# One load of expert numbers per chunk, and a new order of work on every engine

**Profiler page.** The page is one execution under the profiler, slowest core; times in us unless marked ns, Lnnn a source line. Parts: engine busy times, 40 slices in busy tenths (PEclk is TensorE's granted clock), DMA queues, the critical chain, the costliest instruction groups (busy, mean ns, idle before and its releaser), DMA issues.

```text
span 240.0 us, 5975 instructions
## 1 busy us (share of the span) xinstructions
PE 205.5 (86%) x1754; PEld 144.1 (60%) x1754; DVE 170.8 (71%) x616; ACT 157.9 (66%) x421; POOL 141.8 (59%) x165
## 2 busy tenths in 40 slices
...
GB/s 144 226 281 264 295 43 4 1 3 3 1 0 36 47 33 140 18 97 113 113 132 146 191 79 113 180 194 146 135 174 203 168 133 103 113 66 22 16 54 44
DMA packets 31630, 25.63 MB, mean 107 GB/s; under 512 B 3016, under 2 KB 29040, under 8 KB 31600
## 3 DMA queue, kind: packets, MB, share of 16 engines
...
## 4 chain that ended last, share of the span: by engine, by line
PE 53%; DVE 16%; issue 13%; DMA 7%; ACT 6%; POOL 3%; SPq 0%; DVEq 0%; ACTq 0%; POOLq 0%
PE ps L1179 7%; PE ps L1159 6%; PE ps L1168 5%; DMA gg<-gs_slots,dest 4%; PE ps L1238 3%; PE ps L1240 3%; PE ps L1239 3%; PE ps L1221 2%; PE ps L1305 2%; DVE w_nat L979 2%; PE ps L1076 2%; PE ps L1068 2%; DVE ssub L810 2%; PE ps L1189 2%; PE ps L1121 2%
## 5 line engine op out<-in xcount | busy, mean ns | idle before, releaser
L537 POOL TENSOR_TENSOR kbd<-kk,headmask 128x512 f32<-128x512 f32 x32 | 40.1, 1274 | 8.2 <-ACT kk L612 7.0
L559 POOL DMA_INDIRECT gg<-gs_slots,dest x32 | 31.2, 975 | 21.6 <-DMA gs_slots<-w_nat 9.3
L548 POOL DMA_INDIRECT xs_slots<-xnB,dest x32 | 31.3, 979 | 20.8 <-DVE dest L955 11.9
L668 ACT ACTIVATE th<-ps 128x256 f32<-128x256 f32 x53 | 20.1, 382 | 16.7 <-PE ps L1240 15.0
L1238 PE MATMUL ps<-w,xsT 128*128 x53 | 21.1, 399 | 11.2 <-DVE w_nat L979 5.4
L979 DVE SCALAR_TENSOR_TENSOR w_nat<-th,ps 128x256 f32<-128x256 f32 x53 | 21.6, 412 | 8.4 <-ACT th L668 8.0
L804 DVE TENSOR_REDUCE mx<-ps 128x8 f32<-128x512 f32 x32 | 21.5, 681 | 7.9 <-PE ps L1159 7.8
L639 ACT ACTIVATE pT<-ps 128x512 f32<-128x512 f32 x32 | 19.0, 595 | 7.2 <-PE ps L1168 6.0
L1179 PEld LDWEIGHTS ps<-vx,pT 128*64 128x64 f32 x512 | 16.9, 137 | 8.9 <-issue 4.3
L810 DVE TENSOR_TENSOR ssub<-ps,mx 128x512 f32<-128x512 f32 x32 | 21.3, 679 | 0.3 <-issue 0.2
L1168 PE MATMUL ps<-ident,prob 128*128 128x128 f32 x128 | 20.6, 285 | 0.8 <-ACT pT L639 0.7
...
## 6 DMA issues: line engine op xcount, KB each, us to landing
...
xs_slots<-xnB,dest POOLq DMA_INDIRECT x32, 2.3
```

Source lines behind the costliest of these rows:

```text
L537: pool.tensor_tensor(kbd[:, i % 2, n, :, :], spread(kk[:, i, 0, bass.ts(n, SEQ)].unsqueeze(1), 1, HPR), headmask[:, :, :], ALU.mult).then_ ...
L548: pool.indirect_dma_start(xs_dram[c % XREG][:, :], bass.IndirectOffsetOnAxis(ap=dest[:, c, k, u:u + 1], axis=0), xn["B"][:, i % XSBUF, t, ...
L559: pool.indirect_dma_start(gg[:, t % 2, k, :], None, gs_dram[c][:, :], bass.IndirectOffsetOnAxis(ap=dest[:, c, k, u:u + 1], axis=0)).then_i ...
```

**Timings so far.**

- time, median of 3: 240.86 us (240.75 to 242.33)
- profiled execution: its own time / its span: 242.06 us / 240.0 us
- TensorE busy, granted clock: 205.5 us (86%), 0.941
- VectorE busy: 170.8 us (71%)
- ScalarE busy: 157.9 us (66%)
- GpSimd busy: 141.8 us (59%)
- chain that ended last: TensorE 53%, VectorE 16%, issue 13%, DMA 7%, ScalarE 6%, GpSimd 3%

**Task.**

```python
x = x + L0_xattn(layernorm(x), ctx, Wq, Wk, Wv, Wo, bo)          # 16 heads, softmax(q k) v
x = x + L0_ffn(layernorm(x), Wg, W1, b1, Wo, bo)                 # top 2 of 8 experts
x = x + L1_xattn(ctx, layernorm(x), Wq)                          # 1 head, causal
x = x + L1_ffn(layernorm(x), W_r, W_k, W_v, mu_r, mu_k)

# L0_ffn
gate = softmax(x @ Wg.T);  val, idx = top_k(gate, 2);  val = val / (val.sum(-1) + 1e-9)
for e in range(8):
    a, b = split(x @ W1[e].T + b1[e], 2)
    out = out + ((a * sigmoid(b)) @ Wo.T + bo) * comb[..., e]
```

**Patch.** Before, TensorE loads the expert numbers of a chunk into 8 registers, anew ahead of each eighth slot: 8 loads in all. After, a step of its own (`E_reg`) loads all numbers of a chunk at once into registers of that chunk: 3 loads in all, of 19, 19 and 15 numbers. The orders of all engines and the turns of three PSUM banks are new. The arithmetic and the number of every other operation stay the same.

```diff
@@ PE_ORDER, the places around the experts
-    N0.0 S1.6 O1.5 T0.6 Y1.5 E0.0 B_T.3 E1.0 N1.0 B_gate.3 E2.0 B_T.4 E3.0 B_gate.4 S0.7 N2.0 B_T.5 E4.0 B_gate.5
...
-    V2.6 V3.6 E14.0 E15.0 T0.7 E16.0 E17.0 O1.6 F_v.7 Y1.6 T1.7 E18.0 V0.7 V1.7 T2.7 O0.7 T3.7 Y0.7 V2.7 V3.7 O1.7
-    Y1.7 B_T.6 B_gate.6 N0.1 G0.0 E0.1 B_T.7 E1.1 B_gate.7 H0.0 N1.1 E2.1 G1.0 E3.1 N2.1 H1.0 E4.1 E5.1 G0.1 B_pos.2
+    T3.4 Y0.4 F_q.7 V2.4 V3.4 T0.5 F_v.5 O1.4 E_reg.0 Y1.4 T1.5 B_T.3 S0.6 B_gate.3 T2.5 V0.5 V1.5 F_ctx.7 T3.5 O0.5
...
+    V0.7 V1.7 E7.0 T3.7 E8.0 O0.7 N3.0 E9.0 Y0.7 E_reg.1 E10.0 E11.0 V2.7 V3.7 E12.0 N4.0 O1.7 E13.0 Y1.7 E14.0
+    E15.0 B_T.6 E16.0 E17.0 B_gate.6 E18.0 B_T.7 B_gate.7 B_pos.2 N0.1 E_reg.2 E0.1 E1.1 N1.1 G0.0 E2.1 E3.1 N2.1
@@ POOL_ORDER
-    W_const.0 F_r.0 K0.0 A_x.0 K1.0 F_r.1 K2.0 K3.0 A_x.1 K0.1 K1.1 K2.1 K3.1 K0.2 A0.0 A1.0 A2.0 A3.0 A4.0 K1.2
...
-    A_x.6 K2.4 K3.4 K0.5 K1.5 K2.5 K3.5 I0.0 I1.0 I2.0 I3.0 I0.1 I1.1 I2.1 I3.1 I0.2 I1.2 K0.6 K1.6 I2.2 I3.2 K2.6
-    K3.6 B_r.3 B_r.4 K0.7 K1.7 K2.7 B_r.5 A_x.7 K3.7 I0.3 I1.3 I2.3 I3.3 I0.4 I1.4 I2.4 I3.4 I0.5 I1.5 I2.5 I3.5
-    B_r.6 J0.0 J1.0 J2.0 J3.0 B_r.7 J0.1 J1.1 J2.1 J3.1 J0.2 J1.2 J2.2 J3.2 C_r.0 I0.6 I1.6 I2.6 I3.6 I0.7 I1.7 I2.7
-    I3.7 C_r.1 D_r.0 J0.3 J1.3 C_r.2 J2.3 J3.3 J0.4 J1.4 J2.4 J3.4 J0.5 J1.5 C_r.3 J2.5 D_r.1 J3.5 D_r.2 C_r.4 J0.6
+    W_const.0 A_x.0 F_r.0 F_r.1 K0.0 K1.0 K2.0 K3.0 K0.1 K1.1 K2.1 K3.1 K0.2 A0.0 A1.0 A2.0 A3.0 K1.2 F_r.2 A4.0
...
+    K2.4 K3.4 K0.5 K1.5 K2.5 K3.5 I0.0 I1.0 I2.0 I3.0 I0.1 I1.1 I2.1 B_r.3 K0.6 I3.1 I0.2 K1.6 K2.6 K3.6 B_r.4 I1.2
+    I2.2 I3.2 K0.7 K1.7 K2.7 B_r.5 K3.7 A_x.6 A_x.7 I0.3 I1.3 I2.3 I3.3 B_r.6 I0.4 I1.4 I2.4 I3.4 I0.5 I1.5 B_r.7
+    I2.5 I3.5 J0.0 J1.0 J2.0 J3.0 I0.6 I1.6 I2.6 I3.6 I0.7 I1.7 I2.7 I3.7 J0.1 J1.1 C_r.0 J2.1 J3.1 J0.2 J1.2 J2.2
+    J3.2 C_r.1 J0.3 J1.3 J2.3 D_r.0 J3.3 J0.4 J1.4 J2.4 J3.4 J0.5 C_r.2 J1.5 J2.5 D_r.1 J3.5 C_r.3 J0.6 J1.6 J2.6
@@ SP_ORDER
-    P5.1 P6.1 P7.1 P8.1 P9.1 P10.1 P11.1 P12.1 P13.1 P14.1 P15.1 P16.1 L0.2 P17.1 P18.1 L1.2 L2.2 P0.2 P1.2 P2.2
+    P5.1 P6.1 P7.1 P8.1 P9.1 P10.1 P11.1 L0.2 P12.1 P13.1 L1.2 P14.1 L2.2 P15.1 P16.1 P17.1 P18.1 L3.2 P0.2 P1.2
...
@@ the registers, TensorE
-            which = [pe.alloc_register(f"which{j}") for j in range(8)]
+            which = [[pe.alloc_register(f"which{c}_{j}") for j in range(SLOTS[c])] for c in range(NCH)]
...
+                if name == "E_reg":
+                    pe.wait_ge(e_reg, i + 1)
+                    pe.load(which[i], zexp[0:1, i, 0:SLOTS[i]])
                 if name == "E":
                     j = BEFORE[i] + n
                     u, b = XTB[i] + n // XT, n % XT
                     o = ps[:, HB + j % 2, :]
-                    if n % 8 == 0:
-                        pe.wait_ge(e_reg, i + 1)
-                        some = min(8, SLOTS[i] - n)
-                        pe.load(which[0:some], zexp[0:1, i, n:n + some])
+                    if n == 0:
                         pe.wait_ge(w1_lo, EXPERTS)
-                    e = pe.snap(which[n % 8], min_val=0, max_val=EXPERTS - 1)
+                    e = pe.snap(which[i][n], min_val=0, max_val=EXPERTS - 1)
```

More of the change, by code:

```diff
@@ L61 @@
 X4B = 4
+PE_FILL = 10
 KDVE = 0
-PE_FILL = 10
 TOP_STEPS = 2
@@ L71 @@
 PE_ORDER = """
[L72 to L76, removed]
@@ L77 @@
-    F_T.6 S1.4 O0.3 T0.4 Y0.3 F_q.6 V2.3 V3.3 F_T.7 T1.4 O1.3 F_v.4 Y1.3 S0.5 V0.4 V1.4 F_ctx.6 T2.4 O0.4 F_k.6 Y0.4
-    T3.4 S1.5 V2.4 V3.4 F_q.7 T0.5 O1.4 F_v.5 Y1.4 T1.5 S0.6 V0.5 V1.5 T2.5 O0.5 F_ctx.7 T3.5 Y0.5 F_k.7 V2.5 V3.5
-    N0.0 S1.6 O1.5 T0.6 Y1.5 E0.0 B_T.3 E1.0 N1.0 B_gate.3 E2.0 B_T.4 E3.0 B_gate.4 S0.7 N2.0 B_T.5 E4.0 B_gate.5
-    E5.0 F_v.6 T1.6 B_pos.1 E6.0 E7.0 E8.0 N3.0 T2.6 E9.0 V0.6 E10.0 V1.6 E11.0 S1.7 O0.6 T3.6 E12.0 Y0.6 N4.0 E13.0
-    V2.6 V3.6 E14.0 E15.0 T0.7 E16.0 E17.0 O1.6 F_v.7 Y1.6 T1.7 E18.0 V0.7 V1.7 T2.7 O0.7 T3.7 Y0.7 V2.7 V3.7 O1.7
@@ L87 @@
-    C_k.2 C_y.3 G0.6 C_r.2 H0.6 C_p.4 C_y.4 G1.6 C_v.2 C_x4.3 H1.6 C_k.3 G0.7 C_T.5 C_r.3 H0.7 C_s.5 G1.7 H1.7 C_T.6
-    C_x4.4 C_v.3 C_p.5 C_s.6 C_y.5 C_T.7 C_k.4 C_s.7 C_p.6 C_y.6 C_r.4 C_x4.5 C_p.7 C_y.7 C_k.5 C_v.4 C_x4.6 C_r.5
-    C_k.6 C_v.5 C_x4.7 C_r.6 C_k.7 C_v.6 C_r.7 C_v.7
+    F_ctx.0 F_ctx.1 W_qkv.0 F_k.0 F_k.1 F_T.0 F_q.0 S0.0 F_v.0 W_sq.0 W_small.0 F_ctx.2 S1.0 T0.0 F_k.2 T1.0 V0.0
+    F_T.1 V1.0 F_q.1 S0.1 O0.0 T2.0 F_T.2 F_q.2 Y0.0 T3.0 S1.1 V2.0 V3.0 T0.1 F_v.1 O1.0 T1.1 Y1.0 S0.2 F_ctx.3 V0.1
@@ new lines @@
+    V1.1 T2.1 F_k.3 O0.1 W0.0 W1.0 F_T.3 T3.1 Y0.1 S1.2 F_q.3 V2.1 V3.1 T0.2 F_v.2 O1.1 T1.2 S0.3 Y1.1 W2.0 F_ctx.4
+    B_T.0 W3.0 T2.2 B_gate.0 F_k.4 V0.2 V1.2 S1.3 O0.2 T3.2 Y0.2 W4.0 F_T.4 V2.2 V3.2 W5.0 F_q.4 O1.2 T0.3 Y1.2
+    F_v.3 S0.4 B_T.1 T1.3 W6.0 B_gate.1 B_T.2 F_ctx.5 T2.3 B_gate.2 F_k.5 V0.3 V1.3 F_T.5 T3.3 O0.3 F_q.5 Y0.3 S1.4
+    B_pos.0 F_T.6 T0.4 F_q.6 W7.0 V2.3 F_T.7 V3.3 T1.4 F_v.4 S0.5 O1.3 F_ctx.6 T2.4 Y1.3 F_k.6 V0.4 V1.4 S1.5 O0.4
+    T3.4 Y0.4 F_q.7 V2.4 V3.4 T0.5 F_v.5 O1.4 E_reg.0 Y1.4 T1.5 B_T.3 S0.6 B_gate.3 T2.5 V0.5 V1.5 F_ctx.7 T3.5 O0.5
@@ new lines @@
+    Y0.5 F_k.7 B_T.4 S1.6 B_gate.4 T0.6 V2.5 V3.5 F_v.6 O1.5 T1.6 Y1.5 S0.7 N0.0 V0.6 V1.6 T2.6 N1.0 O0.6 E0.0 E1.0
+    Y0.6 T3.6 S1.7 B_T.5 E2.0 B_gate.5 E3.0 V2.6 V3.6 T0.7 E4.0 O1.6 F_v.7 Y1.6 T1.7 B_pos.1 N2.0 E5.0 E6.0 T2.7
+    V0.7 V1.7 E7.0 T3.7 E8.0 O0.7 N3.0 E9.0 Y0.7 E_reg.1 E10.0 E11.0 V2.7 V3.7 E12.0 N4.0 O1.7 E13.0 Y1.7 E14.0
+    E15.0 B_T.6 E16.0 E17.0 B_gate.6 E18.0 B_T.7 B_gate.7 B_pos.2 N0.1 E_reg.2 E0.1 E1.1 N1.1 G0.0 E2.1 E3.1 N2.1
+    E4.1 H0.0 E5.1 G1.0 E6.1 E7.1 N3.1 E8.1 E9.1 H1.0 E10.1 E11.1 N4.1 E12.1 E13.1 E14.1 E15.1 E16.1 G0.1 E17.1 N0.2
@@ new lines @@
+    C_T.0 H0.1 E18.1 C_s.0 N1.2 G1.1 E0.2 H1.1 E1.2 C_p.0 N2.2 C_y.0 G0.2 E2.2 E3.2 H0.2 E4.2 G1.2 C_T.1 E5.2 C_s.1
+    H1.2 E6.2 E7.2 C_x4.0 N3.2 E8.2 C_k.0 E9.2 G0.3 C_r.0 H0.3 E10.2 C_v.0 G1.3 E11.2 C_p.1 E12.2 H1.3 C_y.1 E13.2
+    E14.2 G0.4 C_T.2 H0.4 C_s.2 G1.4 C_x4.1 H1.4 C_k.1 G0.5 C_T.3 C_r.1 H0.5 C_s.3 G1.5 C_v.1 H1.5 C_p.2 C_y.2 G0.6
+    C_T.4 C_p.3 H0.6 C_s.4 G1.6 C_y.3 C_x4.2 H1.6 C_k.2 C_p.4 G0.7 C_T.5 C_y.4 C_r.2 C_s.5 C_x4.3 H0.7 C_v.2 C_k.3
+    C_T.6 G1.7 C_p.5 C_s.6 H1.7 C_r.3 C_y.5 C_p.6 C_x4.4 C_v.3 C_y.6 C_T.7 C_k.4 C_s.7 C_x4.5 C_r.4 C_k.5 C_p.7
@@ L90 @@
+    C_v.4 C_y.7 C_x4.6 C_r.5 C_k.6 C_v.5 C_r.6 C_x4.7 C_k.7 C_v.6 C_r.7 C_v.7
 """.split()
 ACT_ORDER = """
[L92 to L109, removed]
+    F_ctx.0 F_ctx.1 W_qkv.0 F_k.0 F_n.0 F_k.1 F_T.0 F_n.1 F_q.0 F_v.0 W_sq.0 F_ctx.2 S0.0 S1.0 T0.0 F_k.2 T1.0 F_T.1
@@ new lines @@
+    F_n.2 F_q.1 W_small.0 S2.0 S3.0 O0.0 F_T.2 T2.0 T3.0 S0.1 S1.1 F_q.2 T0.1 O1.0 F_v.1 T1.1 S2.1 F_ctx.3 F_n.3
+    T2.1 S3.1 F_k.3 O0.1 W0.0 W1.0 F_T.3 T3.1 S0.2 F_q.3 B_n.0 S1.2 T0.2 S2.2 O1.1 F_v.2 T1.2 F_ctx.4 B_T.0 W2.0
+    S3.2 W3.0 F_n.4 T2.2 B_n.1 O0.2 F_k.4 T3.2 S0.3 S1.3 F_T.4 W4.0 W5.0 O1.2 F_q.4 S2.3 T0.3 F_v.3 B_T.1 B_n.2 T1.3
+    B_T.2 F_ctx.5 F_n.5 S3.3 F_k.5 T2.3 F_T.5 O0.3 S0.4 F_q.5 T3.3 F_n.6 S1.4 F_T.6 F_n.7 W6.0 F_q.6 T0.4 F_T.7 S2.4
+    T1.4 B_gate.0 F_v.4 O1.3 F_ctx.6 W7.0 S3.4 S0.5 T2.4 O0.4 F_k.6 S1.5 T3.4 F_q.7 S2.5 T0.5 O1.4 B_n.3 F_v.5 T1.5
@@ new lines @@
+    B_T.3 S3.5 T2.5 O0.5 F_ctx.7 B_n.4 S0.6 T3.5 B_T.4 F_k.7 T0.6 S1.6 S2.6 O1.5 F_v.6 T1.6 N0.0 S3.6 N1.0 O0.6 T2.6
+    U0.0 U1.0 B_n.5 S0.7 B_T.5 S1.7 T3.6 U2.0 U3.0 S2.7 U4.0 O1.6 T0.7 F_v.7 S3.7 B_gate.1 T1.7 U5.0 U6.0 N2.0 T2.7
+    U7.0 U8.0 T3.7 O0.7 N3.0 U9.0 U10.0 U11.0 U12.0 O1.7 N4.0 U13.0 B_n.6 U14.0 U15.0 B_T.6 U16.0 U17.0 B_n.7 U18.0
+    B_T.7 B_gate.2 N0.1 J0.0 U0.1 U1.1 N1.1 U2.1 G0.0 J1.0 U3.1 N2.1 U4.1 U5.1 U6.1 U7.1 G1.0 U8.1 N3.1 U9.1 U10.1
+    U11.1 N4.1 U12.1 U13.1 U14.1 J0.1 U15.1 C_n.0 G0.1 U16.1 U17.1 N0.2 C_T.0 J1.1 U18.1 N1.2 G1.1 C_p.0 J0.2 C_pT.0
@@ new lines @@
+    U0.2 U1.2 G0.2 J1.2 U2.2 C_n.1 U3.2 N2.2 U4.2 C_T.1 G1.2 U5.2 J0.3 D_n.0 U6.2 U7.2 C_x4.0 N3.2 J1.3 U8.2 C_k.0
+    C_sq.0 G0.3 U9.2 J0.4 C_kr.0 C_p.1 U10.2 G1.3 J1.4 C_pT.1 U11.2 U12.2 C_n.2 U13.2 U14.2 G0.4 C_T.2 J0.5 D_n.1
+    G1.4 C_x4.1 C_n.3 J1.5 C_k.1 G0.5 C_p.2 C_T.3 C_sq.1 C_kr.1 G1.5 J0.6 C_pT.2 C_n.4 C_p.3 G0.6 J1.6 C_T.4 C_out.0
+    C_pT.3 D_n.2 G1.6 J0.7 C_x4.2 C_p.4 C_n.5 C_pT.4 C_k.2 G0.7 C_sq.2 C_T.5 D_n.3 C_kr.2 J1.7 C_x4.3 C_n.6 C_p.5
+    C_T.6 G1.7 C_pT.5 C_k.3 C_sq.3 D_n.4 C_p.6 C_kr.3 C_pT.6 C_x4.4 C_n.7 C_out.1 C_T.7 D_n.5 C_k.4 C_sq.4 C_x4.5
@@ L110 @@
+    C_p.7 C_kr.4 C_k.5 C_pT.7 D_n.6 C_sq.5 C_out.2 C_x4.6 C_kr.5 C_out.3 C_k.6 D_n.7 C_out.4 C_x4.7 C_sq.6 C_out.5
+    C_kr.6 C_k.7 C_sq.7 C_kr.7 C_out.6 C_out.7
 """.split()
 DVE_ORDER = """
-    F_ln.0 F_ln.1 F_ag.0 F_m.0 F_ln.2 F_ln.3 F_ln.4 F_ag.1 F_m.1 M0.0 M1.0 S0.0 S1.0 F_ag.2 M2.0 M3.0 S2.0 S3.0
-    W_mix.0 R0.0 O0.0 M0.1 S0.1 Y0.0 M1.1 S1.1 W_gate.0 R1.0 O1.0 F_ln.5 M2.1 M3.1 Y1.0 S2.1 S3.1 B_ln.0 R0.1 O0.1
-    F_ln.6 F_ln.7 M0.2 S0.2 W_small.0 Y0.1 M1.2 S1.2 B_ag.0 R1.1 O1.1 W0.0 B_m.0 Y1.1 M2.2 W1.0 S2.2 Q0.0 B_ln.1
@@ L115 @@
[L115 to L134, removed]
+    F_ln.0 F_ag.0 F_ln.1 F_ln.2 F_ag.1 F_m.0 W_gate.0 F_m.1 M0.0 M1.0 S0.0 S1.0 M2.0 W_mix.0 M3.0 S2.0 S3.0 F_ln.3
```

48 lines of the change are left out of this document (35 added, 13 removed).

**Estimate beforehand.** No single engine was taken as the bound: TensorE, 86% busy, waits for VectorE, register loads and transfers. Savings of 2.0, 4.15 and about 2.2 us, 8.3 us at most, were cut to 4.4 us, giving 236.5 us, range 231 to 242 us.

**Outcome.** Change in run time: +2.7%.

| | before | after |
|---|---|---|
| time, median of 4 executions | 241.06 us (240.75 to 242.33) | 248.62 us (246.48 to 251.92) |
| ratio to before, 95% interval | 1 | 1.0273 [1.0162, 1.0385] |
| the same ratio, taken again later on one chip with two other kernels | 1 | 1.0262 [1.0172, 1.0352] |
| TensorE busy, its granted clock in the profiled execution | 205.5 us, 0.941 | 211.0 us, 0.938 |

The changed kernel is slower, by 2.6 to 2.7%. The changed kernel's executions scatter more (246.48 to 251.92 us) than those of the kernel before (240.75 to 242.33 us), and the profiled one, of 251.92 us, is the longest; a second traced execution of the same kernel took 245.54 us, and where the two traces differ, the text says so.

The account below looks back on a forecast made before the run.

Parts of the forecast that it names:

- the sum: Three savings on TensorE's path: 2.0 us of loads, 4.15 us of transfer, about 2.2 us of VectorE; 8.3 us at most.
- Eight loads of 1.51 us become three: Expert-number loads on TensorE's queue: three ahead of the slots leave five away, saving 1.27 and 0.72 us on the chain.
- About 2.2 us of VectorE's standing behind GpSimd's multiplications goes: A two-element VectorE operation took 2.47 us beside two GpSimd multiplications; keeping such pairs apart would save about 2.2 us.
- The 4.15 us transfer of chunk 2's first slots leaves the chain: Expert stage: earlier scatters and an earlier load should hide most of this 4.15 us behind chunk 1's matmuls.
- The strongest counter-case: TensorE waits before chunk 1's first slot, 5.3 us for chunk 2's list plus 1.5 us load: 244 us; no own chance.
- About half of 8.3 us: Discount on the whole saving: 4.4 us counted on, since gathers, stores and attention's own chain stand close behind.

**Why the prediction was wrong.**

The forecast was 236.5 us, faster by 1.8%; the kernel is slower by 2.6 to 2.7%. The step that failed above all is a term that the sum put at nothing: it counted what the change takes off TensorE's path, and no work that the new orders move onto it.

**The main cause** is one of the new order's choices on VectorE. The six additions of the output bias of chunk 0 now stand together right ahead of the operation that ends group 4's attention, for which TensorE waits, and beside three multiplications that GpSimd runs back to back. One addition, 0.35 us elsewhere, stands for 4.28 us. Before, the same additions stood apart in three pairs of 0.60 us, and none was held. With the loads of expert numbers as they were, the new orders stand at 1.0138 [1.0076, 1.0201] of the kernel before; with these additions alone moved to a much later place they stand at 0.9891 [0.9822, 0.9960]. In the traces of these two kernels TensorE loses 6.65 us there: 3.06 us of waiting, and 3.59 us because its clock then runs at half for some ten microseconds (eight matmuls take 1.97 us in place of 1.09 us). In the kernel before, the granted clock shows no dip between 30 and 138 us, and this place is near 90 us.

**The second cause** is the load of a whole chunk's numbers at once: 1.2% in the new orders (1.0262 with it, 1.0138 with eight loads), and 2.0% when it alone is put into the old orders (1.0202 [1.0143, 1.0262]). Without both faults the ratio is the 0.9891 above, so the rest of the new orders may be a gain of 1.1%; but that rests on three of ten executions, and the median of all ten is 242.93 us beside 241.06 us of the kernel before, so the gain is not shown. The shares -1.1, 2.5 and 1.2 are steps from one kernel to the next and add up to 2.6% by the way they are taken. What was tested is that the two faults do not hide each other: the kernel with both undone was expected at 0.98 to 0.99 if they add up and at 0.995 or more if not, and measured 0.9891 [0.9822, 0.9960].

Point by point:

- *Eight loads of 1.51 us become three, so five loads' time is saved, 2.0 us of it on the chain.* This step failed. The sum let a whole chunk's load cost what a load of 8 costs, but the three loads took 2.16, 4.98 and 3.64 us: the same 53 numbers took 12.4 us in eight loads and 10.8 us in three, and loads of a single number 0.31 to 0.49 us. TensorE's idle time behind the loads did not fall either. It was 8.7 us behind the eight, one of which left no gap at all, and is 10.8 us behind the three (1.92, 4.94 and 3.98 us). In place of the 1.27 and 0.72 us that the sum took off the chain, the two later loads now stand on it with 1.97 and 2.61 us. Placing the loads ahead of the slots did not hide them: each gap begins where its load does.
- The Trainium skill ("Runtime: NRT & Kernel Launch", section "Instruction fetch mechanics") puts a register load at about 200 ns per register, even in bulk. The traces agree on the size in sum and not load by load: 0.10 to 0.36 us per register in the eight loads before, 0.11, 0.26 and 0.24 us in the three after. At 0.2 us for each of 53 registers it would be an estimate of 10.6 us, beside 12.4 and 10.8 us measured.
- *About 2.2 us of VectorE's standing behind GpSimd's multiplications goes, if the new order keeps such pairs apart.* The "if" failed. The longest such stand was 2.47 us before and is 4.28 us after, in one of the bias additions, and it lies on the path. The term was also too large: behind the stand of 2.47 us TensorE was idle for 1.31 us.
- The Trainium skill ("SBUF — State Buffer", section "Who interferes with whom") says that a VectorE instruction with two SBUF inputs contends with a GpSimd instruction that reads SBUF, and that the ports they share are an exclusive lock. The trace agrees: an addition with two SBUF inputs took 4.28 us beside the multiplications and 0.35 us elsewhere. It goes further: the addition stood until the run of three had ended, and for 1.86 us at most once one of GpSimd's scatters lay between each two.
- *The 4.15 us transfer of chunk 2's first slots leaves the chain.* This held: no such piece is on the chain in either trace of the changed kernel. What it brought in time no run shows. The transfers' share of the chain is 3% in one trace and 6% in the other, against 7% before.
- *The strongest counter-case: chunk 1's first slot waits for chunk 2's whole list, 6.8 us of idle TensorE, and the time is 244 us.* The gap came near its price, by other parts: 0.56 + 1.72 + 1.44 us of waits where 5.3 us were priced, and 3.98 us for the load where 1.5 us were, 7.7 us together. With eight loads again and the bias additions moved, the waits for the list (0.57 + 1.71 + 1.44 us) are still there, and the ratio is 0.9891, so they are not what sets the changed kernel apart from that one. No run took them away, so what they cost stays open. The direction of this case was right, in part by luck: its reason was not the main one.
- *About half of 8.3 us.* The discount for what might go wrong allowed for a smaller gain only. A whole order written anew can put a dear operation on the path, and VectorE's two orders, read side by side, show the candidate: three bias steps in a row right ahead of the end of group 4's attention, which before stood apart between other steps. The prediction did not look for work that had moved onto TensorE's waiting chain.

What stays open: the sizes. Estimated from the intervals, the additions' share is 2.5 points, give or take 0.9, and the loads' 1.2, give or take 1.1; by medians of all executions the additions' share is 1.1 points with eight loads, and 2.2 points where the load at once stayed and one variance step was moved along with them. Open also is what the additions would cost in their new place if nothing held them: with scatters put between GpSimd's multiplications one addition still stood for 1.84 us, the clock still fell, and that kernel, 1.0105 [1.0005, 1.0206], cannot be told from the one with the multiplications together, 1.0138. That the clock costs 3.59 us is read from the two traces and was not tried by itself. A stand of 3.5 to 4.1 us of another small VectorE step, near 45 us, with TensorE idle for 2.8 to 2.9 us behind it, came in four of eight traces of the new orders and in neither of the two of the old ones; what it adds on average was not measured.
